# A decoder layer on one core: four changes of order in its main loop, and y summed transposed

## The chip, the cores and the metric

The kernel runs on one core of a Trainium2 chip. The metric is the device time of one execution in microseconds (us); the lower, the better. The core has a matrix engine (PE, whose weight loads are shown apart as PEld), a vector engine (DVE), a scalar engine (ACT), a general engine (POOL) and DMA queues, nearly all of which the sync engine (SP) issues. Each engine runs its own list of instructions in order and waits on semaphores for the others.

## The reference

Float32 throughout; 4 sequences of 512 tokens, 512 channels. Three parts, each behind a layer norm and added to x:

```python
x = x + attn(layernorm(x), w_q, w_k, w_v, w_o)      # 16 heads of 32, causal softmax; ternary weights, 8-bit activations
x = x + ssm(ctx_1024, layernorm(x), ...)            # selective scan; the normed x is its gate z
x = x + moe(layernorm(x), router_w, w_gate, w_up, w_down)   # 8 experts, the best 2 of each token
```

The scan is what the change touches. u comes from ctx by a projection, a short convolution and silu; delta, B and C come from u by projections. For each of 512 channels e and 16 states n, over 512 steps of time t:

```python
delta = softplus(dt_proj_w @ dt_lo + dt_proj_b)
state[e, n] = state[e, n] * exp(delta[e, t] * A[e, n]) + delta[e, t] * u[e, t] * B[n, t]
y[e, t]     = sum over n of state[e, n] * C[n, t]
out = (y + D[e] * u) * silu(z)      # then its two axes are swapped
```

## The kernel before, in words

Nothing plans the order at run time: each engine's list is written by hand, one function for each engine, and the names below are those functions' helpers.

A front stage (norm, quantising, the projections of ctx, u) comes first, then the main loop, then a join, then the routed experts. The main loop has 16 turns, one for each sequence and each group of 128 channels. A turn does two jobs side by side, in 16 steps (n = 0 to 15), one for each state n:

The scan of 128 channels, time along the free axis (tiles of 128x512). For a state n, ACT makes dA = exp(delta * A) into one of two banks, two steps ahead. dBu = du * B (du is delta * u) is made by DVE for odd n and by POOL for even n (`drive`); DVE reads du from a copy in the bank ps_du, which ACT writes at the end of each turn for the next one. DVE scans (line 1387) into h, POOL multiplies by C (`times_C`, line 568) into hC, and PE adds hC to the bank ps_y by a product with the identity (`accumulate`, line 1013), three steps later (LAG). D times u is added in the same way at step 4 (line 1073). After 16 states ACT copies ps_y home to uy (`y_home`, line 749), in step 2 of the next turn; only then may the next turn's first sum begin. B and C come as rows from DRAM, spread over all partitions, into four slots each, which SP refills as the products with them end.

The attention of four heads. In steps 0 to 6 PE makes the 16 blocks of scores (`scores`, lines 1028 and 1030, order in MAX_STEP) into two banks by turns, and DVE takes each block's row maximum (line 1406). From the maxima DVE makes two bf16 parts (mhl), PE transposes them at step 7, and ACT copies them to mT. In steps 8 to 15, two blocks a step, PE makes the scores again, transposed, with the maxima subtracted (`scores_t`, lines 1041 to 1044), ACT takes exp (line 805), and PE multiplies with V (`values`, line 1056), two blocks later; the last two blocks' `values` come at step 0 of the next turn. DVE divides by the sums (`head_out`).

Between them the turn prepares the next one: PE projects delta's input (step 1), q (step 3) and k (step 5) through the one bank ps_misc; ACT and POOL make softplus in 4 and 5 parts (`softplus_mid` and `softplus_end`; on ACT one part in each of steps 2 to 5, on POOL steps 5 to 9 of DELTA_STEP), of which du is the last part; DVE and ACT split q and k into two f16 parts, and SP stacks these by DRAM.

In a step, ACT first waits for scan n and makes dA of n + 2, then does the rest of that step; PE first does the sum that is due, then scores, projections and the transposed part; DVE does its drive of n + 1, scan n, then evictions and maxima; POOL its drive of n + 1, then the product with C of n - 1, then a softplus part.

In the join, for each of the four sequences, the attention's output is quantised and projected, and the gate is applied: ACT makes silu of the normed x into j_z (tokens of the channel axis by time, as the reference swaps the axes), DVE multiplies it by uy (line 1477), PE transposes the product (`gate_t`, line 1149) into three banks ps_z, and DVE adds it to xa (line 1482), then takes the statistics for the next norm.

Of the kernel before, what the change touches and what calls it, by code (L numbers as in the profile page):

```python
# [19 lines left out]
P = 128  # L20
# [4 lines left out]
TB = S // P  # L25
# [23 lines left out]
FRONT_DVE, JOIN_DVE = 27, 25  # L49
# [26 lines left out]
DELTA_STEP = [5, 6, 7, 8, 9]  # L76
# [39 lines left out]
def decoder_layer(nc, x, ctx_t, w_attn_t, in_w_t, ssm_par, xp_t, dt_w_t, router_t, wg_t, wu_t, wd_t,  # L116
                  k_square, k_sel, k_shift, k_head, k_route, out):
    x_tok = x.rearrange("b (t p) c -> b p t c", p=P)
    with ExitStack() as ctx:
# [15 lines left out]
        def take(name, shape, dt, size):  # L135
# [52 lines left out]
        j_m = at("j_m", 144 * KB, [P, 2, E], F32)  # L188

# [137 lines left out]
        d_jx, j_used, j_quant, j_tr, j_trev, j_proj, j_x1, j_stats, j_rstd, j_silu, j_zt, j_gate, j_gated = map(  # L327
            sem, ("d_jx", "j_used", "j_quant", "j_tr", "j_trev", "j_proj", "j_x1", "j_stats", "j_rstd",
                  "j_silu", "j_zt", "j_gate", "j_gated"))
# [186 lines left out]
        def _(pool):  # L516
# [53 lines left out]
            def turn(it, c, last):  # L570
                for n in range(NST):
                    if n + 1 in POOL_DBU:
                        drive(it, n + 1, c)
                    if n == NST - 1 and not last:
                        pool.wait_ge(du_done, it + 2)
                        drive(it + 1, 0, 1 - c)
                    if n >= 1:
                        times_C(it, n - 1)
                    if n in DELTA_STEP:
                        softplus_end((it + 1) % TURNS, 1 - c, it + 2, DELTA_STEP.index(n))  # L580
                times_C(it, NST - 1)
# [51 lines left out]
        def _(act):  # L633
# [117 lines left out]
            def turn(it, first):  # L751
                b, g = it // NG, it % NG
                for n in range(NST):
# [15 lines left out]
                    if DT_STEP < n < DT_STEP + 5:  # L769
                        softplus_mid((it + 1) % NG, it + 2, (it + 1) % 2, n - DT_STEP - 1)  # L770
                    if n == LAG - 1 and not first:
                        y_home(it - 1)
                    if n == Q_STEP + 1:
# [32 lines left out]
                act.wait_ge(du_done, it + 2)  # L806
                act.wait_ge(dBu_dve, it * NDV + 2 * NDV)
                apart(act, act_steps)
                nc.scalar.activation(ps_du[:], du[:, (it + 1) % 2], ACT.Copy).then_inc(dup_done, 1)  # L809
# [126 lines left out]
        def _(pe):  # L936
# [71 lines left out]
            def accumulate(it, n):  # L1008

                pe.wait_ge(hC_done, it * NST + n + 1 + NCC)  # L1010
                if n == 0:
                    pe.wait_ge(y_ev, it + 1)
                mm(ps_y[:], identF[:], hC[:, n % NHC], start=n == 0, stop=n == NST - 1,  # L1013
                   skip_group_check=True).then_inc(y_acc, 1)
# [45 lines left out]
            def turn(it, first):  # L1060
                b, g = it // NG, it % NG
                for n in range(NST):

                    if n >= LAG:
# [3 lines left out]
                    if n == 0 and not first:  # L1068
                        for i in range(16 - VALUE_LAG, 16):
                            values(it - 1, i)  # L1070
                    if n == LAG + 1:
                        pe.wait_ge(Du_done, it + 1)
                        mm(ps_y[:], identF[:], pT[:, 2], start=False, stop=False, skip_group_check=True)
                    for m in MAX_STEP[n]:
                        scores(it, m)
# [68 lines left out]
            def gate_t(b, tiles):  # L1144
                for t in tiles:
                    pe.wait_ge(j_gate, b * TB + t + 1)
                    pe.wait_ge(j_gated, b * TB + (t - 1 if t == 3 else 1))
# [110 lines left out]
        def _(dve):  # L1258
            own = Chain(dve, dve_own)
            v = nc.vector  # L1260
            for free, count in ((scan_done, NDB), (dBu_dve, NDV), (o_ev, 2), (j_x1, 2), (j_gated, 1), (j_used, 1),
# [210 lines left out]
            def gated(b):  # L1472

                for t in range(TB):
                    dve.wait_ge(j_silu, b * TB + t + 1)
                    apart(dve, dve_steps)
                    v.tensor_tensor(j_z[:, t], j_z[:, t], uy[:, b * TB + t], ALU.mult).then_inc(j_gate, 1)
                for t in range(TB):
                    dve.wait_ge(j_zt, b * TB + t + 2)
                    apart(dve, dve_steps)  # L1480
                    part = xa[:, bass.ts(b, TB), t * P:(t + 1) * P]
                    v.tensor_tensor(part, part, ps_z[t % 3][:].rearrange("p (t c) -> p t c", t=TB),
                                    ALU.add).then_inc(j_gated, 1)
                dve.wait_ge(j_gated, b * TB + TB + 1)
# [33 lines left out]
            with dve.Fori(0, NB - 1) as b:  # L1518
                own.turn(b, JOIN_DVE)
                quantise(b + 1)  # L1520
                gated(b)
# [8 lines left out]
            gated(NB - 1)  # L1530
# [171 lines left out]
```

## Time and profile before

| what | us |
|---|---|
| median of 3 runs | 1388.79 |
| lowest and highest run | 1388.18, 1391.33 |
| the profiled execution | 1385.98 |
| its span, first to last instruction | 1384.0 |

The profile is of one execution. Its page gives each engine's busy share of the span: PE 73%, PEld 44%, DVE 66%, ACT 46%, POOL 50%. The other views are of the same execution: a window row sums busy time in a stretch; a timeline row is one instruction, or several of a kind run together (x4), with its start in us from the span's start, its length, engine, line, operation, output and inputs, and in brackets how long the engine had idled and what ended that. Lengths of instructions that follow one another can overlap by the depth of the engine's pipe, so the step from start to start is the better measure of a busy engine. The granted clock of PE is given as a share of 2.4 GHz; 0.50 is 1.2 GHz. The main loop lies between about 129 and 896 us, the join behind it up to about 1015.

### The profile page before, as it was taken

The page shows a single profiled execution, that of the slowest core. Times are in us where ns is not written, and L with a number is a line of the kernel's source. Part 1 is how long each engine was busy: PE and PEld are TensorE (multiplying, and loading weights), DVE is VectorE, ACT ScalarE, POOL GpSimd, SP SyncE. Part 2 cuts the span into 40 slices and gives each one's busy share as a digit, 9 for nine tenths or more (in the row PEclk, how much of TensorE's full clock was granted, in tenths as well). Part 3 has the DMA queues.
Part 4 walks back from the last instruction along what each step waited for, and adds up shares of the span by engine and source line. Part 5 has one row for each costly group of instructions (what it writes and reads, how often), then busy time and mean ns, then how long its engine had stood idle before and what let it go on. Part 6 is the DMA issues. An engine that isn't in the chain of part 4 may idle for free.

```text
span 1384.0 us, 24707 instructions
## 1 busy us (share of the span) xinstructions
PE 1016.3 (73%) x5712; PEld 615.6 (44%) x5713; DVE 917.1 (66%) x1589; ACT 635.3 (46%) x1131; POOL 685.2 (50%) x561
## 2 busy tenths in 40 slices
PE   2584978887887888788788878745530399999970
PEld 1231545544553454355445535524420266666640
DVE  4996876787678777767876786776767343434336
ACT  3565555554655555455546545534448322222210
POOL 0003877886787788678777877600018311111110
PEclk9687899999999999999999999977655699999995
DMA  9903767766676677577667756354243323232319
GB/s 339 332 17 97 223 197 223 226 189 201 220 226 182 203 231 213 176 224 224 195 201 229 220 175 212 111 208 164 106 141 153 122 76 91 76 91 76 91 56 361
DMA packets 139640, 245.56 MB, mean 177 GB/s; under 512 B 15536, under 2 KB 40624, under 8 KB 139616
## 3 DMA queue, kind: packets, MB, share of 16 engines
q1 hardware_dynamic: 131632, 222.46, 51.3%
q0 software_dynamic: 5680, 18.65, 3.6%
q10 hardware_dynamic: 2304, 4.20, 0.8%
q8 instruction: 8, 0.13, 0.0%
q14 instruction: 16, 0.13, 0.0%
HBM read 203.49 MB, written 41.75 MB: 177 GB/s over the span
## 4 chain that ended last, share of the span: by engine, by line
PE 48%; DVE 21%; issue 17%; ACT 6%; DMA 3%; DVEq 1%; SPq 1%; ACTq 1%; POOL 1%; POOLq 0%
PE bank L1013 9%; PE bank L1056 8%; PE bank L1231 5%; DVE h L1387 5%; PE bank L1213 5%; PE bank L1214 5%; DVE mx L1406 5%; PE bank L1041 2%; PE bank L1044 2%; PE bank L995 2%; DMA o_r<-pair_y 1%; DVE f_cv L1320 1%; PE bank L1201 1%; PE bank L1028 1%; ACT vf L788 1%
## 5 line engine op out<-in xcount | busy, mean ns | idle before, releaser
L568 POOL TENSOR_TENSOR hC<-h,Cs 128x512 f32<-128x512 f32 x256 | 333.7, 1312 | 156.2 <-DVE h L1387 151.4
L1387 DVE TENSOR_TENSOR_SCAN h<-bank,dBu 128x512 f32<-128x512 f32 x256 | 307.8, 1212 | 39.4 <-POOL dBu L561 39.4
L1013 PE MATMUL bank<-hC,identF 128*128 128x512 f32 x512 | 285.9, 640 | 32.3 <-ACT uy L749 32.3
L761 ACT ACTIVATE bank<-delta,negA 128x512 f32 (+1 forms) x256 | 176.5, 689 | 266.0 <-DVE h L1387 262.1
L1056 PEld LDWEIGHTS bank<-vf,pT 128*128 128x128 f32 x1280 | 169.1, 191 | 8.9 <-issue 7.6
L805 ACT ACTIVATE pT<-bank,cqk 128x512 f32<-128x512 f32 (+3 forms) x256 | 133.0, 526 | 85.3 <-PE bank L1044 80.4
L561 POOL TENSOR_TENSOR dBu<-du,Bs 128x512 f32<-128x512 f32 x128 | 162.2, 1267 | 19.0 <-DMA Bs<-bc_rows 10.7
L1056 PE MATMUL bank<-vf,pT 128*128 128x33 f32 x1280 | 166.3, 264 | 0.0
L621 POOL DMA_INDIRECT pair_y<-e_y,ids x39 | 37.4, 959 | 222.3 <-DVE e_y L1621 216.6
L1369 DVE TENSOR_TENSOR dBu<-bank,Bs 128x512 f32<-128x512 f32 x128 | 86.6, 676 | 91.7 <-ACT bank L809 87.8
L1406 DVE TENSOR_REDUCE mx<-bank 128x1 f32<-128x128 f32 (+3 forms) x256 | 113.1, 483 | 48.5 <-PE bank L1030 48.3
L1213 PE MATMUL bank<-wg,e_xT 128*128 x468 | 140.9, 314 | 0.0
L1214 PE MATMUL bank<-wu,e_xT 128*128 x468 | 140.8, 314 | 0.0
L1028 PE MATMUL bank<-k_st,q_st 128*128 (+4 forms) x256 | 74.1, 327 | 80.8 <-DVE mx L1406 65.9
L1013 PEld LDWEIGHTS bank<-hC,identF 128*128 128x128 f32 x512 | 86.5, 200 | 57.1 <-issue 44.8
L1041 PE MATMUL bank<-q_st,k_st 128*128 (+4 forms) x256 | 77.2, 301 | 25.9 <-ACT mT L784 17.6
L1028 PEld LDWEIGHTS bank<-k_st,q_st 128*128 (+1 forms) x256 | 26.9, 106 | 144.1 <-issue 132.6
L1610 DVE SCALAR_TENSOR_TENSOR e_a<-bank,e_s 128x352 f32<-128x352 f32 x39 | 20.5, 525 | 99.3 <-ACT e_s L912 99.3
L1231 PE MATMUL bank<-wd,e_aT 128*128 (+1 forms) x351 | 82.2, 379 | 1.3 <-DVE e_aT L1615 1.3
L1044 PE MATMUL bank<-mT,shift 128*128 128x512 bf16 (+3 forms) x256 | 76.5, 299 | 0.0
L1201 PE MATMUL bank<-identF,e_x 128*128 128x128 f32 x156 | 24.4, 280 | 67.2 <-issue 65.7
L912 ACT ACTIVATE e_s<-bank 128x352 f32<-128x352 f32 x39 | 18.1, 464 | 114.4 <-PE bank L1214 114.4
(226 smaller groups left out, 1749.9 us busy)
## 6 DMA issues: line engine op xcount, KB each, us to landing
Bs<-bc_rows SPq DMA_DIRECT2D x256, 256.0 KB, 3.9
Cs<-bc_rows SPq DMA_DIRECT2D x256, 256.0 KB, 3.8
slots_x<-zeros SPq DMA_DIRECT2D x1, 10023.0 KB, 37.6
e_x<-slots_x SPq DMA_DIRECT2D x39, 257.0 KB, 3.2
q_st<-q_parts SPq DMA_DIRECT2D x64, 128.0 KB, 3.6
k_st<-k_parts SPq DMA_DIRECT2D x64, 128.0 KB, 3.9
o_r<-pair_y SPq DMA_DIRECT2D x16, 512.0 KB, 9.9
wg<-in_wg_t SPq DMA_DIRECT2D x8, 704.0 KB, 10.0
```

Of the source, the lines that this page charges most:

```text
L561: nc.gpsimd.tensor_tensor(dBu[:, n % NDB], du[:, c], Bs[n % NBB][:], ALU.mult).then_inc(dBu_pool, 1)
L568: nc.gpsimd.tensor_tensor(hC[:, n % NHC], h[:, n % NH], Cs[n % NCC][:], ALU.mult).then_inc(hC_done, 1)
L761: nc.scalar.activation(ps_dA[(n + 2) % NDA][:], delta[:, nx % 2], ACT.Exp, scale=negA[:, nx % NG, (n + 2) % NST:(n + 2) % NST + 1]).then_i ...
L805: nc.scalar.activation(pT[:, i % NPT, 0:w], ps_sc[i % 2][:, 0:w], ACT.Exp, scale=cqk[:, 0:1]).then_inc(exp_done, 1)
L1013: mm(ps_y[:], identF[:], hC[:, n % NHC], start=n == 0, stop=n == NST - 1, skip_group_check=True).then_inc(y_acc, 1)
L1028: mm(ps_max[m % 2][:, 0:w], q_st[:, it % 2, hh, qt * P:(qt + 1) * P], k_st[:, it % 2, hh, 0:w], start=True, stop=False, skip_group_check=True)
L1056: last = mm(ps_o[hh % 2][:, qt * (HD + 1):(qt + 1) * (HD + 1)], pT[:, i % NPT, (qt - kt) * P:(qt - kt + 1) * P], vf[:, kt, hh], start=kt = ...
L1213: mm(bank[1 + c][:, 0:FI], xs, wg16[:, e, part, k], start=first, stop=final)
L1214: last = mm(bank[3 + c][:, 0:FI], xs, wu16[:, e, part, k], start=first, stop=final)
L1231: last = mm(bank[6 + c][:], a, wd16[0:w, e, part, f], start=f == 0 and n_term == 0, stop=f == FK - 1 and n_term == 2)
L1387: v.tensor_tensor_scan(h[:, n % NH], ps_dA[n % NDA][:], dBu[:, n % NDB], 0.0, ALU.mult, ALU.add).then_inc(scan_done, 1)
L1406: v.tensor_reduce(mx[:, qt, hh:hh + 1], ps_max[m % 2][:, 0:(qt + 1) * P], AX, ALU.max).then_inc(max_done, 1)
```

## The change

Five edits:

- ACT's copy of du into ps_du moves from the end of the turn to step 14, behind that step's exponential dA.
- In each step PE does the scores for the maxima, and at step 0 the last two `values` of the turn before, ahead of the sum of y. On ACT `y_home` moves ahead of the softplus parts.
- The softplus parts move: on ACT two in step 2 and two in step 3; on POOL in steps 4, 4, 5, 6 and 6.
- POOL makes its dBu two states ahead, the next turn's first one in step 14.
- y is summed transposed: for each state PE does four 128x128 transposes, hC as the stationary operand and the identity as the moving one, each adding into its quarter of ps_y; D times u goes the same way. So uy holds time on partitions. In the join PE therefore transposes silu's result itself, DVE multiplies the transposed gate from ps_z by uy into j_g, and adds j_g to xa. j_g lies where the quantising has its scratch, so it waits for that, and the semaphore j_gated is gone: j_gate counts the multiplications.

The diff, cut to its core:

```diff
 KB = 1024
-FRONT_DVE, JOIN_DVE = 27, 25
+FRONT_DVE, JOIN_DVE = 27, 29
...
-DELTA_STEP = [5, 6, 7, 8, 9]
+DELTA_STEP = [4, 4, 5, 6, 6]
+SOFT_STEP = {2: [0, 1], 3: [2, 3]}
...
+        j_g = at("j_g", 144 * KB, [P, E], F32)
...
             def turn(it, c, last):
                 for n in range(NST):
-                    if n + 1 in POOL_DBU:
-                        drive(it, n + 1, c)
-                    if n == NST - 1 and not last:
+                    if (n + 2) % NST in POOL_DBU and n + 2 < NST:
+                        drive(it, n + 2, c)
+                    if n == NST - 2 and not last:
                         pool.wait_ge(du_done, it + 2)
                         drive(it + 1, 0, 1 - c)
                     if n >= 1:
                         times_C(it, n - 1)
-                    if n in DELTA_STEP:
-                        softplus_end((it + 1) % TURNS, 1 - c, it + 2, DELTA_STEP.index(n))
+                    for part in range(5):
+                        if DELTA_STEP[part] == n:
+                            softplus_end((it + 1) % TURNS, 1 - c, it + 2, part)
                 times_C(it, NST - 1)
...
-                    if DT_STEP < n < DT_STEP + 5:
-                        softplus_mid((it + 1) % NG, it + 2, (it + 1) % 2, n - DT_STEP - 1)
                     if n == LAG - 1 and not first:
                         y_home(it - 1)
+                    for part in SOFT_STEP.get(n, []):
+                        softplus_mid((it + 1) % NG, it + 2, (it + 1) % 2, part)
+                    if n == NST - 2:
+                        act.wait_ge(du_done, it + 2)
+                        act.wait_ge(dBu_dve, it * NDV + 2 * NDV)
+                        apart(act, act_steps)
+                        nc.scalar.activation(ps_du[:], du[:, (it + 1) % 2], ACT.Copy).then_inc(dup_done, 1)
...
-                act.wait_ge(du_done, it + 2)
-                act.wait_ge(dBu_dve, it * NDV + 2 * NDV)
-                apart(act, act_steps)
-                nc.scalar.activation(ps_du[:], du[:, (it + 1) % 2], ACT.Copy).then_inc(dup_done, 1)
...
-                mm(ps_y[:], identF[:], hC[:, n % NHC], start=n == 0, stop=n == NST - 1,
-                   skip_group_check=True).then_inc(y_acc, 1)
+                for t in range(TB):
+                    last = mm(ps_y[:, t * P:(t + 1) * P], hC[:, n % NHC, t * P:(t + 1) * P], identF[:],
+                              start=n == 0 and t == 0, stop=n == NST - 1, is_transpose=True, skip_group_check=True)
+                last.then_inc(y_acc, 1)
...
+                    if n == 0 and not first:
+                        for i in range(16 - VALUE_LAG, 16):
+                            values(it - 1, i)
+                    for m in MAX_STEP[n]:
+                        scores(it, m)
                     if n >= LAG:
                         accumulate(it, n - LAG)
                     elif not first:
                         accumulate(it - 1, NST + n - LAG)
-                    if n == 0 and not first:
-                        for i in range(16 - VALUE_LAG, 16):
-                            values(it - 1, i)
                     if n == LAG + 1:
                         pe.wait_ge(Du_done, it + 1)
-                        mm(ps_y[:], identF[:], pT[:, 2], start=False, stop=False, skip_group_check=True)
-                    for m in MAX_STEP[n]:
-                        scores(it, m)
+                        for t in range(TB):
+                            mm(ps_y[:, t * P:(t + 1) * P], pT[:, 2, t * P:(t + 1) * P], identF[:], start=False, stop=False,
+                               is_transpose=True, skip_group_check=True)
...
             def gate_t(b, tiles):
                 for t in tiles:
-                    pe.wait_ge(j_gate, b * TB + t + 1)
-                    pe.wait_ge(j_gated, b * TB + (t - 1 if t == 3 else 1))
+                    pe.wait_ge(j_silu, b * TB + t + 1)
+
+                    pe.wait_ge(j_gate, b * TB + (t - 1 if t == 3 else 1))
...
-            def gated(b):
-
-                for t in range(TB):
-                    dve.wait_ge(j_silu, b * TB + t + 1)
-                    apart(dve, dve_steps)
-                    v.tensor_tensor(j_z[:, t], j_z[:, t], uy[:, b * TB + t], ALU.mult).then_inc(j_gate, 1)
+            def gated(b, quantised):
+
+                dve.wait_ge(j_quant, quantised * TB)
+                dve.wait_ge(j_silu, b * TB + TB)
+                apart(dve, dve_steps)
                 for t in range(TB):
                     dve.wait_ge(j_zt, b * TB + t + 2)
-                    apart(dve, dve_steps)
+                    v.tensor_tensor(j_g[:], ps_z[t % 3][:], uy[:, b * TB + t], ALU.mult).then_inc(j_gate, 1)
+                    dve.wait_ge(j_gate, b * TB + t + 2)
                     part = xa[:, bass.ts(b, TB), t * P:(t + 1) * P]
-                    v.tensor_tensor(part, part, ps_z[t % 3][:].rearrange("p (t c) -> p t c", t=TB),
-                                    ALU.add).then_inc(j_gated, 1)
-                dve.wait_ge(j_gated, b * TB + TB + 1)
+                    own.link(v.tensor_tensor(part, part, j_g[:].rearrange("p (t c) -> p t c", t=TB), ALU.add))
                 stats(b, j_stats2)

```

## Rows read from the trace of the kernel before

**Rows 1.** Windows of one turn: us, then busy us of PE, PEld, DVE, ACT, POOL

```profile
415.37:463.15 47.78, 39.27 (x226) 23.43 (x226) 35.14 (x55) 25.82 (x48) 36.52 (x29) 0.96 0.69 209
...
415.73:439.45 23.72, 17.00 (x76) 7.82 (x75) 20.06 (x35) 9.88 (x16) 16.35 (x13) 0.93 0.56 171
...
442.20:463.51 21.31, 20.80 (x144) 15.11 (x145) 12.32 (x17) 14.62 (x30) 18.66 (x16) 1.00 0.84 258
```

**Rows 2.** Timeline of DVE in that turn: start us, us, instructions [idle before]

```profile
416.50 0.60 DVE L1406 TENSOR_REDUCE mx<-bank 128x1 f32<-128x128 f32 x2
...
422.26 0.89 DVE L1406 TENSOR_REDUCE mx<-bank 128x1 f32<-128x256 f32 x2 [0.30 <-PE bank L1030]
...
426.71 0.89 DVE L1406 TENSOR_REDUCE mx<-bank 128x1 f32<-128x512 f32 x2 [1.83 <-PE bank L1030]
...
430.61 0.89 DVE L1406 TENSOR_REDUCE mx<-bank 128x1 f32<-128x256 f32 x2 [0.70 <-PE bank L1030]
...
439.45 1.21 DVE L1387 TENSOR_TENSOR_SCAN h<-bank,dBu 128x512 f32<-128x512 f32 x1
...
462.54 0.69 DVE L1369 TENSOR_TENSOR dBu<-bank,Bs 128x512 f32<-128x512 f32 x1 [5.86 <-ACT bank L809]
```

**Rows 3.** Timeline of PE in that turn

```profile
415.73 0.22 PE L1028 MATMUL bank<-k_st,q_st 128*128 x1
...
424.66 1.48 PE L1013 MATMUL bank<-hC,identF 128*128 128x512 f32 x2 [2.23 <-ACT uy L749]
...
430.25 0.27 PE L1028 MATMUL bank<-k_st,q_st 128*128 x1
...
442.20 0.39 PE L1041 MATMUL bank<-q_st,k_st 128*128 x1 [1.18 <-ACT mT L784]
...
461.98 1.10 PE L1013 MATMUL bank<-hC,identF 128*128 128x512 f32 x2
...
462.93 0.75 PE L1056 MATMUL bank<-vf,pT 128*128 128x33 f32 x6
```

**Rows 4.** Timeline of ACT in that turn

```profile
423.93 0.59 ACT L749 ACTIVATE uy<-bank 128x512 f32 x1
...
456.65 0.68 ACT L761 ACTIVATE bank<-delta,negA 128x512 f32 x1
...
461.81 0.59 ACT L809 ACTIVATE bank<-du 128x512 f32 x1
```

**Rows 5.** Timeline of PE in the expert stage, two groups of transposes

```profile
1157.74 0.60 PE L1201 MATMUL bank<-identF,e_x 128*128 128x128 f32 x4
...
1158.18 0.49 PE L1221 MATMUL bank<-identF,e_a 128*128 128x128 f32 x3
```

**Rows 6.** Windows, PEclk behind POOL's busy time is the granted clock

```profile
425.30:428.60 3.30, 3.30 (x11) 1.47 (x9) 1.89 (x4) 1.04 (x2) 2.24 (x2) 0.50 0.21 66
...
919.02:923.60 4.58, 4.22 (x26) 3.78 (x27) 3.63 (x6) 1.08 (x2) 0.00 (x0) 0.50 0.14 51
...
923.70:924.20 0.50, 0.50 (x8) 0.50 (x6) 0.00 (x0) 0.50 (x2) 0.00 (x0) 1.00 0.00 0
```

**Rows 7.** Timeline of PE, the projections of q and of k (line 995)

```profile
426.68 1.91 PE L995 MATMUL bank<-xqT,wT 128*128 x4
...
431.93 1.03 PE L995 MATMUL bank<-xqT,wT 128*128 x4
```

**Rows 8.** Timeline of DVE in the join, a batch of the loop and the last

```profile
918.28 2.49 DVE L1477 TENSOR_TENSOR j_z<-j_z,uy 128x512 f32<-128x512 f32 x4
...
925.46 2.47 DVE L1433 BATCH_NORM_STATS2 bn<-xa 128x6 f32 x4
...
996.08 2.81 DVE L1477 TENSOR_TENSOR j_z<-j_z,uy 128x512 f32<-128x512 f32 x4 [0.99 <-ACT j_z L825]
...
1001.70 2.47 DVE L1433 BATCH_NORM_STATS2 bn<-xa 128x6 f32<-128x512 f32 x4
```

**Rows 9.** Timeline of PE in the join

```profile
919.02 2.82 PE L1149 MATMUL bank<-identF,j_z 128*128 128x128 f32 x12 [13.01 <-DVE j_z L1477]
```

More of the change, by code:

```diff
@@ L325, in decoder_layer @@
         main_done = sem("main_done")
-        d_jx, j_used, j_quant, j_tr, j_trev, j_proj, j_x1, j_stats, j_rstd, j_silu, j_zt, j_gate, j_gated = map(
+        d_jx, j_used, j_quant, j_tr, j_trev, j_proj, j_x1, j_stats, j_rstd, j_silu, j_zt, j_gate = map(
             sem, ("d_jx", "j_used", "j_quant", "j_tr", "j_trev", "j_proj", "j_x1", "j_stats", "j_rstd",
-                  "j_silu", "j_zt", "j_gate", "j_gated"))
+                  "j_silu", "j_zt", "j_gate"))
         j_stats2, j_rstd2, j_nm2, j_norm, j_nt, j_ntev, j_lg, j_lgev = map(
@@ L1260, in _ @@
             v = nc.vector
-            for free, count in ((scan_done, NDB), (dBu_dve, NDV), (o_ev, 2), (j_x1, 2), (j_gated, 1), (j_used, 1),
+            for free, count in ((scan_done, NDB), (dBu_dve, NDV), (o_ev, 2), (j_x1, 2), (j_gate, 1), (j_used, 1),
                                 (j_lgev, 1), (e_trev, 1), (e_act, 2), (e_atev, 1), (e_dev, 2)):
@@ L1520, in _ @@
                 quantise(b + 1)
-                gated(b)
+                gated(b, b + 2)
                 residual(b + 1, range(2))
@@ L1529, in _ @@
             own.ended(NB - 1)
-            gated(NB - 1)
+            gated(NB - 1, NB)
             router_mean(NB - 1)
```

## The prediction

> **What bounds the kernel now.** The page comes first: its busy shares (PE 73%, DVE 66%, POOL 50%, ACT 46%) name no engine that is full, and its line for lines puts most of the work into one loop, 16 alike turns. So I read one turn in the timelines of the single engines, then the stretches between the points where the path changes hands. A turn takes 47.78 us; PE is busy longest, 39.27 of it, DVE 35.14 and POOL 36.52 for 29 instructions, 1.26 each [rows 1]. So the turn is a relay, and it has three legs, between the times at which these rows are cut.
>
> Leg 1, 23.72 us, from the first score to scan 7 (415.73 to 439.45): DVE is busy 20.06 of it, PE 17.00 [rows 1, 2]. Here the 16 maxima stand between the scans on DVE and their scores stand behind the sums of y on PE. DVE waits for scores three times: 0.30, 1.83 and 0.70 us [rows 2]. The 1.83 is a chain: ACT evicts y at 423.93, after both first softplus steps; PE's first sum into the emptied bank starts at 424.66, and only behind it stand the next scores [rows 3, 4].
>
> Leg 2, 2.75 us (439.45 to 442.20): scan 7, then on ACT the next exponential and mT's copy, then the first transposed score.
>
> Leg 3, 21.31 us (442.20 to 463.51): PE is busy 20.80 of it [rows 1]. ACT, with 14.62, and DVE, with 12.32, wait for it. DVE's first drive of the next turn waits 5.86 us for du's copy [rows 2], which stands behind ACT's last exponential, at 461.81 [rows 4].
>
> **The change part by part.**
>
> Du's copy. It moves from ACT's end of the turn to step 14, just behind the exponential at 456.65, so some 4.5 us earlier [rows 4]. It waits for POOL's du and for DVE's eight drives. The last drive stands on DVE ahead of scan 14, for which that exponential waits already; du will be ready many steps before. Behind the copy on ACT stand the last four exponentials of the scores, for which PE waits: a copy is 0.59 [rows 4], and ACT has 21.31 - 14.62 = 6.7 us to spare in the leg, so I cost it at nothing and at 0.5 at most. DVE then does its first drive and scan 0 while PE finishes leg 3. On the path that gives little: a maximum can begin 0.36 us behind its scores (430.25 to 430.61 [rows 2, 3]), so the first at 416.09 and no longer behind scan 0 at 416.50: 0.41 us.
>
> Maxima first, softplus early. The scores go ahead of the sums on PE, and y's eviction ahead of the softplus on ACT. The three waits of DVE, 2.83 together, lose their cause: scores 7 and 8 no longer stand behind y's eviction, 5, 6, 9 and 10 no longer behind a sum. What is late next is DVE itself, busy nearly all of leg 1. The softplus now begins behind the eviction; PE's projection of q waits for it, about as late as today, and DVE needs it only after scan 4. Leg 1 becomes 23.72 - 0.41 - 2.83 = 20.48.
>
> At the turn's end the last two products with V and the first scores pass one sum, which leaves the path: 0.95 (461.98 to 462.93 [rows 3]).
>
> The sum of y. One sum is two instructions and 0.95 us today. It becomes four transposes of 128x128, with a weight load each. The trace has such groups: four take 0.44 us from start to start at full clock (1157.74 to 1158.18 [rows 5]). None of them adds into a bank, so I bound the price by 0.44 below and today's 0.95 above and take 0.44, the same form of instruction. Seven sums stand in leg 3; the first is hidden behind ACT's first exponentials, so 6 x 0.51 = 3.06. ACT's 14.62 lies under what is left: leg 3 becomes 21.31 - 0.95 - 3.06 = 17.30. In leg 1 its other sums, and that of D times u (line 1073), shed some 4 us of PE's work more, which nobody awaits.
>
> dBu two ahead. No instruction is added. On POOL a drive passes one product with C, and the five softplus steps close up into steps 4 to 6. It matters since DVE comes 3 us sooner to the scans of the second half. SP loads each slot of B behind the drive that frees it, so drives and loads move together; a drive may wait up to about 1 us for a load, off the path while POOL has 41.7 - 36.5 = 5 us free a turn. I cost it at nothing.
>
> The clock. One stretch a turn runs at half speed now: 425.30 to 428.60 at 0.50 (1.2 GHz) [rows 6], right behind PE's wait until 424.66 [rows 3]. There four matmuls of the projection took 1.91 us, at 1.00 the same four 1.03 [rows 7]. In the new leg 1 PE's work shrinks more than the leg does, so I expect another such stretch. It does 1.65 us of full-speed work in 3.3, so it costs between 0 (PE ahead of DVE) and 1.65; two on the path would be 3.3. I take 1.2, because V's projection and mT's transposes stand near the path there.
>
> The join. Now four products back to back, transposes, four additions; afterwards transposes of the bare gate while DVE still quantises, then eight dependent operations of a little over 0.69, some 5.8 us. In the loop the statistics then start at 918.28 + 5.8 = 924.1 and not at 925.46 [rows 8]: -1.3, three times. In the last batch nothing is quantised, and DVE waits for all four gates, until about 996.08 + 2.81 - 0.69 = 998.2; 1004.0 and not 1001.70 [rows 8]: +2.3. Together -1.6.
>
> **Sum.** 20.48 + 2.75 + 17.30 + 1.2 = 41.7 us a turn, 6.05 less. Fifteen turns give 90.8. The first has no turn before it and no eviction in its leg 1; I give it leg 3's 4.0 less half the clock's share, 3.4. With the join: 95.8. The profiled execution took 1385.98 us (its span is 1384.0), so 1290; it lay 2.8 under the median, 1388.79, so as a median 1293.
>
> **Rivals.**
>
> The clock falls. If transposes did not keep the granted clock up, leg 3 with its sums as transposes could run at 1.2 GHz: up to 17.3 us more, a turn of about 59, 11.3 more than now, 16 x 11.3 = 180: 1569. It decides from where about 7 of leg 3's 17.3 us run at half clock. For it speaks that PE's columns thin out. Against it stands one stretch of the trace: after 13.01 us of idling PE did nothing but transposes (lines 1149 and 1130) from 919.02 to 923.60, at 0.50, and from 923.70 the clock is 1.00 [rows 6, 9]. So transposes raised it. The Trainium skill, TensorE: Matmul & The Clock Gate, Part 4: PE-mode transpose, says that the full clock does not engage for transposes, since they do not count as PE being busy in the same way. By that rule this rival would be the forecast; the trace disagrees.
>
> POOL becomes the bound. It idles 23.72 - 16.35 = 7.4 us in leg 1 now [rows 1], waiting for scans. If that stays while leg 3 shrinks, the turn is 36.5 + 7.4 = 43.9, 3.9 less: 15 x 3.9 + 5 = 63.5, 1325. The packed softplus speaks for it; against it, that scans come faster in leg 1 and drives fill the gaps.
>
> The sum stays at 0.95. Adding in a bank, or the wait for each load, may cost what the stream did: 3.06 more a turn, 44.8, 3.0 less: 15 x 3.0 + 2 = 47, 1342. For it: no row adds by transpose. Against it: the form is the same and the loads are short.
>
> Better than forecast: no stretch at half clock on the path. 40.5 a turn, 7.25 less: 15 x 7.25 + 5.6 = 114.4, 1274; a few us less if leg 2 gains too.
>
> **How the numbers follow.** Forecast 0.55, better 0.12, POOL 0.14, no cheaper sum 0.11, the clock 0.08. The likeliest one's own range is 1274 to 1326, by the two bounds of the clock (40.5 and 43.8 a turn). The range takes in the case better by a dozen more and the dear sum: 1262 to 1345; outside are the clock and the far ends. A difference of 0.2% is what a measurement can tell here, 2.8 us. Faster 0.91: all but the clock, less 0.01 for an exact loss of all terms; slower 0.08.
>
> **What would show it.** Step by step in the profile of the changed kernel: a turn of 41 to 43 us; no wait of DVE for du's copy; the waits of the maxima for scores under 0.5 us a turn; transposes 0.11 apart and leg 3 in about 17.3 us; POOL busy near 87%; PE's clock in the loop not under 0.90. A clock near 0.6 in the loop, scans that wait for POOL by more than 3 us a turn, or transposes 0.2 apart at full clock would each prove it wrong, in that order of damage.

## The result, and the profile after

| | before | after |
|---|---|---|
| median of the runs, us | 1389.61 (1388.18 to 1391.33) | 1349.53 (1345.37 to 1356.59) |
| profiled execution, us | 1385.98, span 1384.0 | 1345.37, span 1343.6 |
| mean granted clock | 0.889 | 0.841 |

The ratio is 0.9716 [0.9671, 0.9762]: faster by 40 us, where 96 were forecast; 1349.5 lies above 1293 and above the range's end, 1345.

The profiled time splits at the first score of the loop and of its last turn, and at the first reduction and the last logits of the join:

| us | to the loop | 15 turns | turn 16 | join | behind it | span |
|---|---|---|---|---|---|---|
| before | 134.1 | 711.5 | 48.5 | 123.6 | 366.3 | 1384.0 |
| after | 137.0 | 662.9 | 43.9 | 131.3 | 368.5 | 1343.6 |

So the loop's 16 turns gave 53.2 (760.0 to 706.8) where 94.2 were forecast (90.8 and the first turn's 3.4), and the join took 7.7 instead of giving 1.6. The front end, which the change doesn't touch, began the loop between 133.9 and 138.8 in all the kernels below: not told apart here.

One turn of after, cut as in [rows 1]: whole, leg 1, leg 2, leg 3, and 5 us out of leg 3 (us, then busy us of PE, PEld, DVE, ACT, POOL; clock, DMA share, GB/s).

```profile
403.56:446.27 42.71, 31.97 (x260) 24.85 (x260) 35.06 (x55) 25.42 (x48) 36.38 (x30) 0.96 0.77 233
403.56:423.85 20.29, 13.09 (x96) 8.39 (x95) 19.46 (x36) 9.96 (x16) 19.74 (x16) 0.97 0.66 211
423.85:426.59 2.74, 1.82 (x11) 1.02 (x9) 2.74 (x5) 1.33 (x3) 2.46 (x3) 0.62 0.82 244
426.59:446.27 19.68, 17.06 (x156) 15.44 (x157) 12.86 (x18) 14.13 (x30) 14.18 (x13) 1.00 0.87 255
...
436.00:441.00 5.00, 4.52 (x43) 4.10 (x41) 1.28 (x2) 2.61 (x5) 3.21 (x3) 1.00 1.04 264
```

In this turn leg 1 is what the working made it: 20.29 for 20.48, with DVE busy 19.46 of it. Leg 3 is not: 19.68 for 17.30. PE was busy all but 0.5 us of this leg before [rows 1]; now it is idle for 2.6 of 19.68. This is one of the shorter turns: the mean of 15 is 44.19, with 20.97, 2.89 and 20.33 in the legs, and they run from 42.1 to 47.3, where before's settled to 47.78 each. In the page's chain of the work that ended last, DMA's share is up from 3% to 14%, POOL's from 1% to 8%, and PE's is down from 48% to 31%.

What DVE and POOL wait for in leg 3 is new. DVE's timeline in this turn, then POOL's (start us, us, instruction, idle before and its releaser):

```profile
439.72 0.69 DVE L1378 TENSOR_TENSOR dBu<-bank,Bs 128x512 f32<-128x512 f32 x1 [4.08 <-DMA Bs<-bc_rows]
...
445.14 0.69 DVE L1378 TENSOR_TENSOR dBu<-bank,Bs 128x512 f32<-128x512 f32 x1 [1.89 <-DMA Bs<-bc_rows]
```

```profile
437.79 1.27 POOL L563 TENSOR_TENSOR dBu<-du,Bs 128x512 f32<-128x512 f32 x1 [3.29 <-DMA Bs<-bc_rows]
...
443.72 1.27 POOL L563 TENSOR_TENSOR dBu<-du,Bs 128x512 f32<-128x512 f32 x1 [2.21 <-DMA Bs<-bc_rows]
```

PE stands behind these waits by way of ACT: a scan waits for its drive, the next dA for that scan, and in ACT's list the next exponentials of the scores stand behind that dA. ACT, then PE:

```profile
441.75 0.69 ACT L764 ACTIVATE bank<-delta,negA 128x512 f32 x1 [2.13 <-DVE h L1396]
```

```profile
443.69 0.28 PE L1047 MATMUL bank<-q_st,k_st 128*128 x1 [0.85 <-ACT pT L813]
```

PE's 2.6 us are this wait, one of 0.48 for a product of POOL's, and one of 1.28 for the first exponentials of the leg, which was 0.50 before. Behind the first 5 us of leg 3 PE idles 1.5 us a turn in the mean of 15.

The wait for du's copy (5.86 in [rows 2]) is gone; in its place the drives of the second half wait for B. Over the whole run, DVE and POOL (us in total, times, longest):

```profile
POOL dBu L563 <- DMA Bs<-bc_rows: 101.0, 31, 7.0
...
DVE dBu L1378 <- DMA Bs<-bc_rows: 94.4, 31, 6.9
```

Before, POOL's was 10.7 and DVE's was not among the 60 largest. A transfer of B takes somewhat longer (over the whole run 4.2 us to landing, 3.9 before; in leg 3 of the turn here 5.3, and 4.7 before); above all it is issued late. The waits of SP's own list, after and then before, say behind what:

```profile
SPq L405 <- POOL hC L570: 257.2, 136, 4.4
```

```profile
SPq L403 <- POOL hC L568: 84.4, 109, 2.1
```

SP issues loads in one written order. The load of C stands there until POOL's product with the old C is done, and behind it stand the stacks of q and k and the next load of B. POOL's products are late because the softplus steps stand between them (lines 541 to 552), as its timeline in the same turn shows; the load of C that waits, the stacks and the load of B follow in SP's:

```profile
414.35 1.07 POOL L541 TENSOR_TENSOR sp_ab<-sp_u,sp_one 128x512 f32<-128x512 f32 x1
415.50 1.27 POOL L543 TENSOR_TENSOR sp_ex<-sp_ex,sp_ab 128x512 f32<-128x512 f32 x1
417.02 1.72 POOL L570 TENSOR_TENSOR hC<-h,Cs 128x512 f32<-128x512 f32 x1 [0.24 <-PE bank L1018]
...
422.64 1.25 POOL L549 TENSOR_TENSOR delta<-delta,sp_ab 128x512 f32<-128x512 f32 x1
424.17 1.27 POOL L552 TENSOR_TENSOR du<-delta,uy 128x512 f32<-128x512 f32 x1 [0.28 <-POOL delta L549]
425.40 1.72 POOL L570 TENSOR_TENSOR hC<-h,Cs 128x512 f32<-128x512 f32 x1
...
428.31 2.49 POOL L570 TENSOR_TENSOR hC<-h,Cs 128x512 f32<-128x512 f32 x2
```

```profile
429.74 0.33 SPq L405 DMA_DIRECT2D Cs<-bc_rows  x1
430.44 1.78 SPq L428 DMA_DIRECT2D q_st<-q_parts  x4
432.31 0.38 SPq L423 DMA_DIRECT2D k_parts<-parts_b  x1
432.95 0.37 SPq L402 DMA_DIRECT2D Bs<-bc_rows  x1
```

The first product of the pair at 428.31 ends at 429.57, the load of C goes out at 429.74, the load of B at 432.95; POOL's drive at 437.79 has waited for that one. By then the DMA engines are full (share 1.04 from 436 to 441). The chain of the work that ended last runs through the same list to the end of the turn, from POOL's product to a load of B that DVE's drive at 445.14 awaits (start us, us, what):

```profile
428.31 1.28 POOL hC L570
429.74 0.33 SPq L405
...
432.31 3.66 DMA k_parts<-parts_b
...
439.35 5.58 DMA Bs<-bc_rows
```

### The profile page after: what moved, and what is told of

It is laid out like the page before. It is cut to its first block, busy times and chain, and to the rows that moved or that the text cites. A ratio compares the mean times of both kernels' runs of the same rounds, so it can differ in the third digit from the quotient of the medians.

```text
span 1343.6 us, 25780 instructions
## 1 busy us (share of the span) xinstructions
PE 949.8 (71%) x6256; PEld 673.7 (50%) x6257; DVE 920.5 (69%) x1589; ACT 630.2 (47%) x1131; POOL 686.0 (51%) x561
## 3 DMA queue, kind: packets, MB, share of 16 engines
q1 hardware_dynamic: 131632, 222.46, 53.2%
## 4 chain that ended last, share of the span: by engine, by line
PE 31%; issue 19%; DVE 18%; DMA 14%; POOL 8%; SPq 6%; ACT 3%; DVEq 1%; POOLq 0%; ACTq 0%
DMA Cs<-bc_rows 7%; PE bank L1240 6%; PE bank L1222 5%; PE bank L1223 5%; POOL hC L570 5%; DVE mx L1415 4%; SPq L428 3%; DMA Bs<-bc_rows 2%; DVE h L1396 2%; PE bank L1018 2%; DMA k_parts<-parts_b 2%; PE bank L1062 2%; DMA o_r<-pair_y 1%; PE bank L1210 1%; PE bank L1166 1%
## 5 line engine op out<-in xcount | busy, mean ns | idle before, releaser
L1018 PE MATMUL bank<-identF,hC 128*128 128x128 f32 x1024 | 180.6, 309 | 16.9 <-POOL hC L570 13.4
L1062 PEld LDWEIGHTS bank<-vf,pT 128*128 128x128 f32 x1280 | 173.3, 197 | 1.6
L1062 PE MATMUL bank<-vf,pT 128*128 128x33 f32 x1280 | 169.9, 270 | 0.0
L1034 PE MATMUL bank<-k_st,q_st 128*128 (+4 forms) x256 | 81.4, 347 | 110.1 <-DVE mx L1415 96.2
L813 ACT ACTIVATE pT<-bank,cqk 128x512 f32<-128x512 f32 (+3 forms) x256 | 130.1, 521 | 44.8 <-PE bank L1050 41.9
L1018 PEld LDWEIGHTS bank<-identF,hC 128*128 128x128 f32 x1024 | 134.5, 165 | 30.5 <-POOL hC L570 19.1
L1047 PE MATMUL bank<-q_st,k_st 128*128 (+4 forms) x256 | 81.3, 318 | 31.8 <-ACT pT L813 24.0
L1050 PE MATMUL bank<-mT,shift 128*128 128x512 bf16 (+3 forms) x256 | 80.4, 314 | 0.0
```

The source lines that it names most:

```text
L813: nc.scalar.activation(pT[:, i % NPT, 0:w], ps_sc[i % 2][:, 0:w], ACT.Exp, scale=cqk[:, 0:1]).then_inc(exp_done, 1)
L1018: last = mm(ps_y[:, t * P:(t + 1) * P], hC[:, n % NHC, t * P:(t + 1) * P], identF[:], start=n == 0 and t == 0, stop=n == NST - 1, is_trans ...
L1034: mm(ps_max[m % 2][:, 0:w], q_st[:, it % 2, hh, qt * P:(qt + 1) * P], k_st[:, it % 2, hh, 0:w], start=True, stop=False, skip_group_check=True)
L1062: last = mm(ps_o[hh % 2][:, qt * (HD + 1):(qt + 1) * (HD + 1)], pT[:, i % NPT, (qt - kt) * P:(qt - kt + 1) * P], vf[:, kt, hh], start=kt = ...
```

## The experiments

In the legs below a turn is the mean of 15, with legs 1, 2 and 3 behind it.

**Halves.** e1_order_only: the four changes of order, y summed by the identity as before, the old join.

```
-                for t in range(TB):
-                    last = mm(ps_y[:, t * P:(t + 1) * P], hC[:, n % NHC, t * P:(t + 1) * P], identF[:],
-                              start=n == 0 and t == 0, stop=n == NST - 1, is_transpose=True, skip_group_check=True)
-                last.then_inc(y_acc, 1)
+                mm(ps_y[:], identF[:], hC[:, n % NHC], start=n == 0, stop=n == NST - 1,
+                   skip_group_check=True).then_inc(y_acc, 1)
```

> The four changes of order alone; y is summed by the matmul with the identity and the join is as before. Theory A (late loads): in the changed kernel leg 3 (first transposed score to the next turn's first score) is held at 20.3 us by loads of B that land late, not by PE. Then a leg 3 with sums of 0.95 us (21.31 - 0.95 = 20.4) costs the same, and a turn takes 44.2 as in the changed kernel; the old join saves some 7: about 1342. Theory B (the clock): transposes and sparser work put PE at half clock 10 us a turn instead of 4, and that is the missing gain. Then the matmul sums keep the clock at 0.96 in the loop, leg 1 is 20.5, a turn 43.6, in all about 1322.

Measured: 1343.96, ratio 0.9665 [0.9638, 0.9691]; turn 44.74 (20.70, 3.19, 20.85). The waits for B are all there without a single transposed sum: POOL 104.5, DVE 102.1.

e2_sum_only: the transposed sum and its join, the old order (the same lines the other way round, in the kernel before).

> The transposed sum and its join alone, the order as before. Theory A (late loads): POOL's products with C are not delayed by a packed softplus here, so the loads keep their pace; leg 3 gets its 7 x 0.51 = 3.5 us, a turn is 44.3, the join costs 7 more: about 1345. Theory B (the clock): transposes alone bring the slow stretches, also into leg 3; the turn gains 2 at most: 1365 or more, with a granted clock in the loop near 0.85 instead of 0.96.

Measured: 1343.32, ratio 0.9668 [0.9635, 0.9701]; turn 44.11 (22.77, 2.74, 18.60), no wait for B in the list. Leg 3 loses 2.7 of the 3.06 forecast for six sums. So each half alone gives 46 to 47 us, join included, and both together 40: the loss is born in the order (e1 has its waits for B at before's clock, 0.887) and shows in full only when PE's leg 3 gets short.

**The loads.** e3_c_ahead1: the changed kernel with C loaded one step ahead, so that the load waits for a product one step older.

```
-AHEAD, C_AHEAD = 3, 2
+AHEAD, C_AHEAD = 3, 1
```

> The changed kernel with C_AHEAD = 1 instead of 2: SP issues each load of C one step later in its list, so that a load of C that waits for POOL holds back the loads of B behind it a step less. Theory A (late loads): the 195 us in which DVE and POOL wait for B in the whole loop fall by at least a third, leg 3 loses about 1 us a turn: about 1333. Theory B (the clock): same as the changed kernel, 1345 to 1356.

Measured: 1310.24, ratio 0.9415 [0.9384, 0.9445]; turn 41.99 (20.78, 2.86, 18.36). SP's waits for the products fall from 257.2 to 42.0, and 39 us of time go with them, with the softplus as packed as in the change, though products now wait for C:

```profile
DVE dBu L1378 <- DMA Bs<-bc_rows: 70.3, 30, 3.7
POOL dBu L563 <- DMA Bs<-bc_rows: 39.1, 30, 6.2
POOL hC L570 <- DMA Cs<-bc_rows: 24.3, 22, 2.1
```

e7_c_ahead0: the same with 0, loaded when it is needed.

```
-AHEAD, C_AHEAD = 3, 2
+AHEAD, C_AHEAD = 3, 0
```

> The changed kernel with C_AHEAD = 0: SP issues the load of C[n] behind dBu[n], so no load of C waits for a product less than four states back. If the order in SP's list is the whole cause of the late B, the waits for B go from 109 (C_AHEAD = 1) towards 60 and the time to about 1300. If the DMA engines, full in leg 3, are what remains, it stays at 1310. If C then comes too late, POOL's waits for C grow from 24 to over 60 us and the time goes back up to 1325.

Measured: 1369.48, ratio 0.9849 [0.9809, 0.989]; POOL's products wait 66.4 us for C, the turn is 46.17. In this kernel the place of C's load in the list has an optimum: too early it blocks B, too late it is missed.

**The clock.** e4_warm: the changed kernel with idle PE kept busy by products that nobody reads.

```
-WARM_MAX, WARM_T = 0, 0
+WARM_MAX, WARM_T = 2, 4
```

> The changed kernel with PE kept busy: two bf16 matmuls of 512 columns ahead of each block of scores, whose result is overwritten (32 a turn), and four more ahead of the first transposed score. Theory B (the clock): PE at 1.00 in nearly the whole loop; leg 1 about 20.5 + 0.4, leg 3 below 19.5: about 1330. Theory A (late loads): the clock rises as well, but the time does not fall: leg 1 gains 0.5 and loses 0.4 to 0.8 by scores that come later, leg 3 stays within 0.5 of 20.3: 1345 to 1360.

Measured: 1351.91, ratio 0.9741 [0.9694, 0.9787]. The mean clock rises from 0.841 to 0.885 and the half-clock stretches shrink from 9.9 to 2.6 us a turn, and the time stays: leg 1 22.77 (+1.8), leg 3 18.86 (-1.5). Alone this doesn't part what the clock gives back from what the added products cost. Other runs do, for leg 3: four turns of after have it wholly at 1.00 and take 18.93 to 19.68 in it, and the kernel e5 below has the same 2.3 us of half clock in leg 3 as after, and a leg 3 2.15 shorter. So the lower clock is not what ate leg 3's gain. In leg 1 it may have cost something: in five turns of after with 10 us or more at half clock ahead of leg 3 (the first turn left out), DVE waits 0.9 to 2.0 us for scores, in the three with at most 3.4 it waits 0.16 to 0.52.

**dBu.** e6_dbu_one: the changed kernel with POOL's drives one step ahead again.

```
-                    if (n + 2) % NST in POOL_DBU and n + 2 < NST:
-                        drive(it, n + 2, c)
-                    if n == NST - 2 and not last:
+                    if n + 1 in POOL_DBU:
+                        drive(it, n + 1, c)
+                    if n == NST - 1 and not last:
```

> The changed kernel with POOL's dBu one ahead again. Theory D: the products with C come one drive earlier, the loads wait less for POOL, 1335 or less. Theory P: unchanged at 1345 to 1356, with the waits of DVE for POOL's dBu back as a second cost of up to 39 us in the loop, as in the kernel before. Theory F: unchanged or slower.

Measured: 1346.72, ratio 0.9674 [0.9624, 0.9724], the interval overlaps that of the change: taking it back gains nothing. The first half of Theory D came true all the same: SP's waits for the products fall from 257.2 to 97.8 us and the waits for B from 195.4 to 107.2. But DVE's scans now wait 31.6 for POOL's drives, and leg 3 stays at 20.45. So these sums of waits don't measure the loss; it depends on whether PE stands behind them: in leg 3 PE waits for ACT's exponentials 1.55 us a turn in after, 1.94 here and 0.44 in e5, the next run, which keeps the drives two ahead.

**The softplus.** e5_soft_spread: the changed kernel with POOL's five steps back where they were.

```
-DELTA_STEP = [4, 4, 5, 6, 6]
+DELTA_STEP = [5, 6, 7, 8, 9]
```

> The changed kernel with POOL's softplus spread over steps 5 to 9 again; ACT's stays early. Theory P (the packed softplus delays POOL's products with C, so the loads of C wait, and B's behind them): SP's waits for POOL fall well below 257 us, the waits for B below 195, and the time goes to 1330 or less. Theory D (POOL's dBu two ahead stands before each product with C and does it): unchanged, 1345 to 1356. Theory F (the faster leg 1 alone does it, since SP's list waits for every product with C anyhow): unchanged as well.

Measured: 1295.49, ratio 0.9318 [0.9296, 0.934]: 54 us under the changed kernel by one line, and 2.5 from the forecast of 1293. The turn is 41.18 (20.28, 2.73, 18.18), eight in a row at 40.96 to 40.98. One of those, whole, leg 1 and leg 3, then SP's list in it:

```profile
342.44:383.41 40.97, 32.08 (x260) 24.97 (x260) 35.47 (x55) 25.57 (x48) 36.82 (x30) 0.96 0.81 243
342.44:362.62 20.18, 12.99 (x96) 8.13 (x95) 19.22 (x35) 9.96 (x16) 19.37 (x16) 1.00 0.76 240
365.36:383.41 18.05, 18.04 (x156) 16.22 (x157) 13.51 (x17) 14.29 (x30) 14.79 (x13) 0.91 0.92 261
```

```profile
365.91 0.33 SPq L405 DMA_DIRECT2D Cs<-bc_rows  x1
...
369.14 0.37 SPq L402 DMA_DIRECT2D Bs<-bc_rows  x1
```

The same load of C goes out 23.47 us into the turn and not 26.18, the same load of B 26.70 and not 29.39: 2.7 earlier, and PE is busy all of leg 3 (behind its first 5 us it idles 0.02 us a turn in the mean, where it idled 1.5). The waits for B are 104.3 and not 195.4; those that are left cost little, as PE no longer stands behind them.

e12_soft_early: as early as in the change, but one step to a gap.

```
-DELTA_STEP = [4, 4, 5, 6, 6]
+DELTA_STEP = [4, 5, 6, 7, 8]
```

> The changed kernel with POOL's five softplus steps at steps 4, 5, 6, 7 and 8: as early as in the change, but one to a step. Theory A (packing is what costs: two steps of it in one gap hold a product with C for 3 to 5 us): near the kernel with steps 5 to 9, 1295 to 1305, SP's waits for POOL's products near 155 us. Rival (being early is what costs: the first steps wait on ACT's new softplus, at the same time as before): near 1349, SP's waits near 257.

Measured: 1315.44, ratio 0.9475 [0.9438, 0.9512]: between the two theories. Turn 42.36 (21.39, 2.74, 18.23): leg 3 is as with steps 5 to 9, SP waits 142.0, so the 2.1 us that leg 3 lost were the packing. But leg 1 is 1.1 longer, and most of that is DVE's busy time, not idle time. Of three of DVE's instructions the length differs. Groups by form in e12, then in after and in e5 (busy us, mean ns):

```profile
L1405 DVE TENSOR_TENSOR parts<-pT,parts 128x512 f16<-128x512 f32 x16 | 23.0, 1436 | 0.0
...
L1420 DVE TENSOR_TENSOR mhl<-mx,mhl 128x16 bf16<-128x16 f32 x16 | 12.9, 809 | 0.6
...
L1419 DVE CAST mhl<-mx 128x16 bf16<-128x16 f32 x16 | 10.6, 665 | 0.5
```

```profile
L1405 DVE TENSOR_TENSOR parts<-pT,parts 128x512 f16<-128x512 f32 x16 | 17.8, 1113 | 0.0
...
L1420 DVE TENSOR_TENSOR mhl<-mx,mhl 128x16 bf16<-128x16 f32 x16 | 8.8, 548 | 0.6
...
L1419 DVE CAST mhl<-mx 128x16 bf16<-128x16 f32 x16 | 7.3, 453 | 0.5
```

```profile
L1420 DVE TENSOR_TENSOR mhl<-mx,mhl 128x16 bf16<-128x16 f32 x16 | 18.0, 1123 | 0.6
...
L1405 DVE TENSOR_TENSOR parts<-pT,parts 128x512 f16<-128x512 f32 x16 | 10.6, 662 | 0.0
...
L1419 DVE CAST mhl<-mx 128x16 bf16<-128x16 f32 x16 | 5.9, 366 | 0.5
```

A timeline of e12 shows why, DVE and then POOL:

```profile
575.80 1.74 DVE L1405 TENSOR_TENSOR parts<-pT,parts 128x512 f16<-128x512 f32 x1
```

```profile
575.72 1.27 POOL L543 TENSOR_TENSOR sp_ex<-sp_ex,sp_ab 128x512 f32<-128x512 f32 x1
```

DVE's instruction, two inputs from SBUF, starts 0.08 behind POOL's and ends 0.55 behind its end: it stood still until POOL was done. In all 16 turns of e12 POOL's started 0.07 to 0.77 ahead, and DVE's ended 0.54 to 0.55 behind POOL's end. In e5 it starts ahead of POOL's (in two turns within 0.01 of it) and takes 0.66 in all 16 turns. L1405 is 12.4 us longer in e12 than in e5, of the 19.9 between the two times. L1419 is 4.7 longer, but L1420 right behind it is 5.1 shorter: these two cancel. Another 4.4 are longer waits of the maxima for scores. The Trainium skill, SBUF — State Buffer, SBUF: two separate sides, says that a VectorE instruction in a two-port mode, or one with two SBUF inputs against a GpSimd instruction that reads SBUF, takes a pair of ports that the two engines share by an exclusive lock, the later one blocked until the first is done; the rows of L1405 agree. That the cast of L1419 runs in such a mode is not shown by a row; it took 1.2 to 1.3 us only where an instruction of POOL's had started just ahead of it.

e11_order_soft: e1 with the same line put back.

```
-DELTA_STEP = [4, 4, 5, 6, 6]
+DELTA_STEP = [5, 6, 7, 8, 9]
```

> The four changes of order without the transposed sum and with the old join, POOL's softplus steps spread over steps 5 to 9 again. Theory (packed steps cost through the loads, whatever the sum of y): leg 1 20.5, leg 2 2.75, leg 3 21.31 - 0.95 = 20.36, a turn of 43.6; 1390 - 15 x 3.8 - 3 = 1330, some 14 under the same with packed steps (1344), waits for B under 60 us. Rival (with the old sum PE sets the end of the turn anyway, and the late loads lie beside it): 1344, as with packed steps.

Measured: 1330.82, ratio 0.9568 [0.9546, 0.959]; turn 43.54 (20.20, 3.02, 20.33), waits for B 77.6 us. Packing costs 13 us where PE fills leg 3 with the dear sum, and 54 where it doesn't. With the steps spread the halves nearly add up: 59 (e11) and 46 (e2), 105 together, against 94 (e5), where with packed steps 46 and 46 stood against 40. Of the 11 that are missing, some 7 would be the one sum that the order takes off the path, which costs 0.95 in e11 and 0.47 in e5 (an estimate: 15 x 0.48).

**The join.** e8_c1_join: e3, and in the join four products back to back into j_z, then four additions; and e9_soft_joined, the same join on e5.

```
                 for t in range(TB):
                     dve.wait_ge(j_zt, b * TB + t + 2)
-                    v.tensor_tensor(j_g[:], ps_z[t % 3][:], uy[:, b * TB + t], ALU.mult).then_inc(j_gate, 1)
+                    v.tensor_tensor(j_z[:, t], ps_z[t % 3][:], uy[:, b * TB + t], ALU.mult).then_inc(j_gate, 1)
+                for t in range(TB):
                     dve.wait_ge(j_gate, b * TB + t + 2)
                     part = xa[:, bass.ts(b, TB), t * P:(t + 1) * P]
-                    own.link(v.tensor_tensor(part, part, j_g[:].rearrange("p (t c) -> p t c", t=TB), ALU.add))
+                    own.mark(v.tensor_tensor(part, part, j_z[:, t].rearrange("p (t c) -> p t c", t=TB), ALU.add))
+                dve.wait_ge(dve_own, own.at + own.n)
```

> C_AHEAD = 1, and in the join the four products go back to back into j_z (free once its transposes are done), then the four additions, so that no operation waits for the one before it. The changed join takes 131 us from its first reduction to the last logits, the join before 124. If the eight dependent operations cost it, the statistics start some 1.8 us earlier in each of four batches: about 1303, with a join of about 124. If the transposes and PE's clock cost it, the join stays near 130, and the time near 1309.

Measured for e8: 1300.76, ratio 0.9362 [0.9342, 0.9382]: 9.5 under e3. The join is 125.8 and not 130.9, which is 5.1 of it; the 15 turns, which this edit leaves alone, took 4.5 less in the profiled executions.

> The changed kernel with POOL's five softplus steps spread over steps 5 to 9 again, and the join's gate pipelined (four products back to back, then four additions). Theory (the join's loss is its own, behind the loop, and adds): the kernel with spread steps took 1295.5 with a join of 130.8 us; the pipelined join took 125.8 in the kernel one load ahead, 5.1 less; so 1290, join under 126, turns unchanged at 41.2. Rival (the join's end is set by something that the spread loop leaves behind it): 1295, the join's gain not seen in the time.

Measured for e9: 1288.0, ratio 0.9269 [0.9247, 0.9291], the best of all. Join 125.6, turn 40.98. It beats both kernels: 61.5 under the changed one. A batch of the join in after and in e9 (DVE's timeline):

```profile
869.83 0.69 DVE L1488 TENSOR_TENSOR j_g<-bank,uy 128x512 f32<-128x512 f32 x1 [0.45 <-DVE j_q L1458]
870.64 0.69 DVE L1491 TENSOR_TENSOR xa<-xa,j_g 128x512 f32 x1
871.59 0.69 DVE L1488 TENSOR_TENSOR j_g<-bank,uy 128x512 f32<-128x512 f32 x1 [0.25 <-DVE xa L1491]
...
876.71 2.47 DVE L1442 BATCH_NORM_STATS2 bn<-xa 128x6 f32 x4
```

```profile
818.30 2.48 DVE L1488 TENSOR_TENSOR j_z<-bank,uy 128x512 f32<-128x512 f32 x4 [0.45 <-DVE j_q L1458]
820.70 2.48 DVE L1492 TENSOR_TENSOR xa<-xa,j_z 128x512 f32 x4
823.34 2.47 DVE L1442 BATCH_NORM_STATS2 bn<-xa 128x6 f32 x4 [0.15 <-DVE xa L1492]
```

Eight dependent instructions take 6.88 us here, 0.81 to 0.95 from one to the next; two groups of four take 5.04.

e10_soft_joined_c1: e9 with C loaded one step ahead.

```
-AHEAD, C_AHEAD = 3, 2
+AHEAD, C_AHEAD = 3, 1
```

> The same with C loaded one step ahead and not two. Theory A (SP's waits for POOL's products, 154.6 us in the kernel with spread steps, still hold up the loads of B behind them): they go, the 104 us in which DVE and POOL wait for B fall to under 60, a turn of 40, 1270 to 1280. Rival (with the steps spread the loads of C are hardly late; one ahead, products wait for C, 24 us in the kernel one load ahead, and bunch with the loads of B): 1290 to 1300, turns of 41.2 or more.

Measured: 1300.6, ratio 0.9368 [0.9341, 0.9395]: 12.6 over e9. What repaired the packed kernel harms the spread one: products wait 22.5 us for C, and the waits for B are 95.8, hardly under e9's 102.8.

## Why the prediction missed

**The step that failed** is in "dBu two ahead": the five softplus steps close up into steps 4 to 6, "drives and loads move together; a drive may wait up to about 1 us for a load, off the path while POOL has 41.7 - 36.5 = 5 us free a turn. I cost it at nothing." Packing the softplus cost 54 us (e5). The working counted POOL's instructions and its free time. It did not follow those that a moved step pushes back: the products with C, the loads of C in SP's list that wait for them, and the loads of B behind those. Nor was the free time where it was needed: in the turn of after POOL is busy 19.74 of leg 1's 20.29 us, and what it has free lies in leg 3, where it waits for B itself. The sign of it stood in the trace of before, in SP's 84.4 us of waits for the products, which the working did not use. The drives two ahead were rightly costed at nothing by themselves: e5 keeps them and loses nothing by them that shows, and taking them back (e6) gains nothing; no run has the spread steps without them. The profiled spans of after and e5 are 47.0 apart: 32.3 of it are leg 3's (20.33 against 18.18, 15 turns), 10.4 leg 1's (20.97 against 20.28), 2.4 leg 2's, the rest lies outside the 15 turns. Leg 3's share is the late loads: 1.9 of its 2.15 us a turn are idle time of PE, and half-clock time is 2.3 us in both. Leg 1's is not DVE's work: L1405 and L1419 are 8.6 longer over the run, but L1420 is 9.2 shorter. DVE waits 7.2 us more for scores, with 5.8 us a turn of leg 1 at half clock against 2.7; that the clock causes these waits was not tried by itself.

**The join** was mis-sized. The eight dependent operations were taken at "a little over 0.69, some 5.8 us": in the last batch they took 5.92, in the loop's batch shown above 6.88, behind an idle 0.45, so the statistics stand 7.33 us behind the quantising where they stood 7.18 [rows 8]. The last batch lost 9.18 - 6.78 = 2.4 (949.94 to 959.12 in after, 994.92 to 1001.70 before), as forecast (2.3). The join lost 7.7 in all; 2.9 follow from these two (3 x 0.15 + 2.4), the rest lies behind the statistics and no run tells where. Part of it may not be the edit's: the old join took 123.6 before and 123.9 in e1, but 127.8 in e11. The pipelined form gave back 5.1 and 5.2.

**Leg 1** was right: 20.48 forecast, 20.29 in the turn above, 20.17 in e5's regular turns; the mean of after is 20.97. The wait for du's copy is gone. DVE's waits for scores, 2.98 a turn before, are 0.16 in the turn above and 0.9 in the mean of turns 2 to 15, where under 0.5 was to be the sign.

**The sum** was right in price: 0.47 from one group to what follows.

```profile
431.26 0.64 PE L1018 MATMUL bank<-identF,hC 128*128 128x128 f32 x4
431.73 0.38 PE L1047 MATMUL bank<-q_st,k_st 128*128 x1
```

Leg 3 was to be 17.30; freed of the late loads it is 18.05, and 17.78 in turns where it runs at 1.00 throughout. So this term was 0.5 short even then: in such a turn PE waits 1.07 us for ACT's first exponentials, where it waited 0.50 before, and the sums at 0.47 instead of 0.44 add 0.2.

**The clock** was feared too much: 1.2 us a turn. e5 has two kinds of turn. Eight have 3.1 us at half clock in leg 3 and 0.3 before it; four have 6.83 us before leg 3 and none in it. Leg 1 is 20.17 to 20.19 in the ones and 20.26 to 20.42 in three of the others, leg 3 18.05 and 17.78. So 6.5 us more of half clock ahead of leg 3, where DVE sets the pace, went with 0.1 to 0.25 us in these three, and with 0.7 in the fourth (20.86); 3.1 in leg 3 went with 0.27. That made up for leg 3's 0.5: e5's regular turn is 40.96, between the forecast's 41.7 and the 40.5 of the better case. That e5's time lies 2.5 from the forecast of 1293 is partly luck: a clock costed too high and a leg 3 and a join costed too low nearly cancel.

**The rivals.** The clock did fall with the transposed sum, but leg 3 did not drop to 1.2 GHz: 3.9 us a turn ran at half clock before and in e1, 10.3 in e2 and 9.9 in after, and of these 3.4 and 2.3 lie in leg 3, where the rival needed about 7. The sign "not under 0.90" was missed by a little: the loop's clock is 0.89 in after, and 0.93 in e5. The leg 3 shown above is at 1.00. That leg mixes transposes with products, so of the Trainium skill's rule on transposes (TensorE: Matmul & The Clock Gate, Part 4: PE-mode transpose), against which the prediction went, [rows 6, 9] remain the plain test. The sum did not stay at 0.95. "POOL becomes the bound" gave 1325 and named the packed softplus, which was the right instruction; but its idle time in leg 1 did not stay (7.4 us before, 0.55 in the turn above), POOL is busy 36.38 of 42.71, and it was not its amount of work: the same work moved by one to three steps gives 54 us back.

## What to carry to other kernels

When a step on one engine moves, list what is pushed back behind it on that engine, then the queues whose next issue waits for those, and then everything that stands behind that issue in the same list: a load that waits for nothing itself can be 3 us late because its neighbour waits. Free time on an engine is no cover if the order on it feeds another engine's loads. Once the dearest engine gets cheap, latent waits like these, which had cost 13 us, cost 54.

## What the runs showed of the hardware

- A DVE instruction with two inputs from SBUF and POOL's excluded each other here: the same subtraction (L1405) takes 0.66 when it starts first and 1.74 when it starts 0.08 behind POOL's. An edit that changes no DVE instruction made leg 1 of e12 1.1 us longer than e5's, 0.8 of it by this one.
- Transposes may add into a bank: four of 128x128 take 0.47 from the group's start to what follows at full clock, against 0.95 for the product with the identity [rows 3].
- The mean granted clock doesn't order the times: 1351.9 at 0.885 (e4), 1288.0 at 0.875 (e9), 1349.5 at 0.841 (after), 1330.8 at 0.885 (e11).
- Products added to fill PE's idle time are not free: in e4 leg 1 grew by 1.8 us, and DVE's waits for scores in it from 1.3 to 2.4 us a turn.
